# Four 512-wide attentions whose exponential is taken with keys on the partitions, and weight loads that are issued first

## Chip, cores and metric

The kernel runs on all 8 NeuronCores of one Trainium2 chip. Each core does an eighth of the batch with the same instruction stream. The metric is device time in microseconds (us) of the slowest core, the median of the runs shown. The chip has two dies of four cores (0 to 3 and 4 to 7).

## The reference, cut to what matters

Activations `x` are 64 sequences of 64 tokens of 128 features. Four pairs of a gated attention and a gated feed-forward follow one another:

```
x = x + tanh(g_xattn[0]) * L0_xattn(ctx, layernorm(x), mask, ...)   # 8 heads of 16, keys and values of ctx
x = x + tanh(g_ffn[0])   * L0_ffn(layernorm(x), ...)                # two layers: causal attention, 8 heads of 64, gated FFN
x = x + tanh(g_xattn[1]) * L1_xattn(...)                            # projection plus picked patches
x = x + tanh(g_ffn[1])   * L1_ffn(...)                              # top 2 of 8 experts
x = x + tanh(g_xattn[2]) * L2_xattn(...)                            # 8 heads of 16, keys and values of ctx
x = x + tanh(g_ffn[2])   * L2_ffn(...)                              # ternary weights, 8-bit activations
x = x + tanh(g_xattn[3]) * L3_xattn(...)                            # 16 heads of 8
x = x + tanh(g_ffn[3])   * L3_ffn(...)                              # ternary weights and a convolution of 3 taps
```

Each attention is `softmax(q k^T + mask) v` over 64 keys. The mask of `L0_xattn` and `L2_xattn` is one of keys, that of the two `L0_ffn` layers is causal:

```
sim = jnp.einsum('bhwid,bhwjd->bhwij', bq, bk)
mask = (i < j) | (i > j + WINDOW) | (j == -1)
sim = jnp.where(mask, -jnp.finfo(sim.dtype).max, sim)
attn = jax.nn.softmax(sim, axis=-1)
out = jnp.einsum('bhwij,bhwjd->bhwid', attn, bv)
```

## The kernel before, in words

A core holds 8 sequences as four tiles (0 to 3) of 128 rows, that is two sequences of 64 tokens per tile. Everything stays on the chip from the first load to the last store. The four tiles are independent of one another and go through the same stages. On each engine a generator per tile yields one stage at a time, and a written-out string of digits (`ORDER`) says whose stage comes next on that engine; a dot is a stage done once (weights, masks, constants). So the order of work is fixed in advance on every engine, and an engine that waits for one tile's data also holds up the other tiles' work behind it. PSUM banks come from a written-out table too (`BANK_TABLE`). A third one (`WARM_TABLE`, 256 in all) puts matmuls on a tile of zeros ahead of some TensorE stages; they do no part of the computation (`still`, L1479).

The stage names that matter: `l0a` is the attention of `L0_xattn`, `l0f0` and `l0f1` are the two layers of `L0_ffn`, `l2a` is the attention of `L2_xattn`, `l3a` that of `L3_xattn`. `_kv` and `_qk` are projections, `_wo` the output projection, `_hid` the hidden layer. In an attention of `l0a`, `l0f0`, `l0f1` and `l2a`, all scores of a tile are 128 queries by 8 heads times 64 keys, 512 columns, and go this way:

- TensorE writes the mask into two PSUM banks with two matmuls of 256 columns in bf16 (L1525, L1596), and adds `q k^T` with the queries on the partitions (L1535: 4 matmuls 64x64x256; L1604: 16 matmuls 64x64x64, in the four quadrants of the array in turn).
- VectorE reduces the maximum per query and head (L1173), then subtracts it from the scores, PSUM to SBUF (L1176).
- ScalarE takes the exponential, SBUF to SBUF (L882).
- TensorE transposes the result with four transposes (`turn_many`, L1499), and ScalarE copies it from PSUM to SBUF (`move`, L866, 128x512).
- TensorE multiplies with the values (L1547, L1760), whose last column of ones gives the sum; VectorE divides (L1185, L1188).

The values are needed in both halves of the partitions, so a pair of DMAs copies half of them: from ScalarE's queue in `l0a` (L942, L943), from SyncE's queue in `l0f0` and `l0f1` (L583, L584).

SyncE issues the groups of loads `FIRST` at once. The groups `REST` come in the written-out order between the copies of values: `w_o`, `w_10`, `w_2`, `lens`, then `kept` (a split bias goes to DRAM, after VectorE made it), `ctx`, `w_qkv1`, `fetched` (waits for `kept`, and brings the bias back as rows), then the other weights. ScalarE's queue issues the groups `BESIDE`, `xin1` (three of the four tiles of x) among them. `ctx` is needed by `patch_sq` on ScalarE (L842).

## Time and profile before

| | |
|---|---|
| median of 3 runs | 231.8 us (231.45 to 232.69) |
| the profiled execution | 233.93 us |
| its slowest core, core 4, first to last instruction | 232.2 us |
| its other cores | 222.9 to 229.2 us |
| TensorE matmuls busy | 207.3 us (89%) |
| of that, matmuls on zeros | 38.1 us |
| VectorE, ScalarE, GpSimd busy | 172.0, 125.5, 88.1 us |

The profile is that of one execution, of its slowest core, and other cores can be asked for. Engines are PE (TensorE matmul), PEld (its weight loads), DVE (VectorE), ACT (ScalarE), POOL (GpSimd), SP (SyncE). A PE record is one pass of an instruction: an fp32 matmul has two records, a transpose or a bf16 matmul has one. Rows of merged instructions give the start, the time from the start of the first to the end of the last, and the count.

### The profile page before, as it was taken

What the parts mean: (1) busy time and instruction counts of PE and PEld (TensorE: products, weight loads), DVE (VectorE), ACT (ScalarE), POOL (GpSimd) and SP (SyncE); (2) the same over time, 40 slices, a digit from 0 to 9 for tenths busy, and PEclk for the clock granted to TensorE, in tenths of its full rate; (3) what the DMA queues carried; (4) which work ended last, traced back from release to release, by engine and by line L of the source; (5) the groups of instructions that cost most, each with busy time, mean ns of one, the idle gap of its engine ahead of it and who ended that gap; (6) DMA issues with size and microseconds to landing.
All of it is one profiled execution on the core that took longest, in us unless ns stands there. A gap on an engine that the chain in (4) does not pass through costs nothing.

```text
span 232.2 us, 5899 instructions; the slowest of 8 cores (222.9 to 232.2 us)
## 1 busy us (share of the span) xinstructions
PE 207.3 (89%) x2269; PEld 149.0 (64%) x2272; DVE 172.0 (74%) x508; ACT 125.5 (54%) x262; POOL 88.1 (38%) x161
## 2 busy tenths in 40 slices
PE   5799999874959999997999999997779899999994
PEld 2576765453848998644789988565655666675343
DVE  1377879984743774899777568989988989658763
ACT  2134535644427457586563614375795569764373
POOL 7577125894035487689901023401601000002000
PEclk9999999999597999999999999999999999999999
DMA  4911002985880000012300014300176000000001
GB/s 105 274 36 16 3 0 52 210 214 114 293 188 3 4 0 3 0 23 68 86 12 3 1 35 120 126 3 3 32 170 165 0 3 0 3 3 0 4 0 45
DMA packets 18599, 14.02 MB, mean 60 GB/s; under 512 B 12226, under 2 KB 16007, under 8 KB 18443
## 3 DMA queue, kind: packets, MB, share of 16 engines
q1 hardware_dynamic: 15695, 13.28, 21.8%
q10 hardware_dynamic: 2876, 0.37, 1.0%
q8 instruction: 18, 0.29, 0.5%
q14 instruction: 10, 0.08, 0.1%
HBM read 12.18 MB, written 0.28 MB: 54 GB/s over the span
## 4 chain that ended last, share of the span: by engine, by line
PE 70%; ACT 8%; issue 6%; DMA 5%; DVE 4%; SPq 2%; POOL 2%; POOLq 1%
PE ps_all L1499 9%; PE ps_all L1479 9%; DMA ctx_s<-in_ctx 5%; PE ps_all L1651 5%; PE ps_all L1849 5%; PE ps_all L1574 4%; PE ps_all L1800 4%; PE ps_all L1491 4%; PE ps_all L1624 4%; PE ps_all L1547 3%; PE ps_all L1604 2%; PE ps_all L1535 2%; ACT wide_b L928 2%; PE ps_all L1818 2%; PE ps_all L1588 2%
## 5 line engine op out<-in xcount | busy, mean ns | idle before, releaser
L619 POOL TENSOR_TENSOR rstd<-mv,minus_half 128x1 f32<-128x1 f32 x40 | 22.3, 560 | 60.7 <-DVE mv L1151 41.6
L1479 PE MATMUL ps_all<-still 128*128 128x256 bf16 x256 | 38.1, 281 | 3.2 <-ACT wide_a L866 1.8
L1479 PEld LDWEIGHTS ps_all<-still 128*128 128x128 bf16 x256 | 24.2, 101 | 16.7 <-issue 8.5
L1173 DVE TENSOR_REDUCE mx<-ps_all 128x8 f32<-128x512 f32 (+1 forms) x24 | 20.7, 868 | 13.4 <-PE ps_all L1604 7.2
L866 ACT COPY wide_a<-ps_all 128x512 f32<-128x512 f32 (+1 forms) x24 | 17.1, 726 | 20.4 <-PE ps_all L1499 17.5
L1499 PE MATMUL ps_all<-ident,wide_b 128*128 128x128 f32 x128 | 20.5, 293 | 4.3 <-issue 2.9
L619 POOL TENSOR_TENSOR wide_a<-wide_a,wide_b 128x512 f32<-128x512 f32 x16 | 22.3, 1414 | 4.8 <-DVE wide_b L1241 4.4
L1499 PEld LDWEIGHTS ps_all<-ident,wide_b 128*128 128x128 f32 x128 | 15.1, 150 | 8.6 <-issue 4.6
L866 ACT COPY wide_c<-ps_all 128x128 f32<-128x128 f32 (+2 forms) x24 | 11.6, 498 | 12.5 <-PE ps_all L1499 5.3
L882 ACT ACTIVATE wide_b<-wide_b 128x512 f32<-128x512 f32 (+1 forms) x20 | 14.3, 717 | 4.7 <-DVE wide_b L1176 4.7
L1176 DVE TENSOR_TENSOR wide_b<-ps_all,mx 128x512 f32<-128x512 f32 (+1 forms) x20 | 15.7, 796 | 0.5
L1574 PE MATMUL ps_all<-w_qkv,qt 128*128 128x512 f32 x32 | 15.2, 597 | 0.2 <-issue 0.2
L866 ACT COPY ht<-ps_all 128x128 f32<-128x128 f32 x20 | 5.1, 267 | 15.1 <-PE ps_all L1491 12.9
L1491 PE MATMUL ps_all<-ident,y 128*128 128x128 f32 x40 | 11.1, 297 | 1.6 <-DVE y L1157 1.6
L1651 PE MATMUL ps_all<-ht,w 128*128 128x128 f32 x96 | 12.5, 279 | 0.0
L895 ACT ACTIVATE wide_c<-ps_all 128x1024 f32<-128x1024 f32 x8 | 8.2, 1026 | 6.8 <-PE ps_all L1574 6.8
L1651 PEld LDWEIGHTS ps_all<-ht,w 128*128 128x128 f32 x96 | 11.4, 192 | 0.0
L1849 PE MATMUL ps_all<-w_conv,wide_c 128*64 128x512 f32 x48 | 11.2, 601 | 0.1
L737 POOL MEMSET wide_c<- 128x4 f32 x4 | 0.4, 101 | 27.6 <-DVE mv L1151 27.6
L1241 DVE TENSOR_TENSOR wide_b<-ps_all,turn 128x512 f32<-128x512 f32 x16 | 10.2, 681 | 0.0
L1227 DVE TENSOR_REDUCE den_and_least<-wide_c 128x16 f32<-128x1024 f32 x8 | 9.7, 1216 | 0.5 <-ACT wide_c L895 0.5
L1604 PE MATMUL ps_all<-wide_a 64*64 64x64 f32 x256 | 6.7, 246 | 3.6 <-issue 2.2
(254 smaller groups left out, 502.5 us busy)
## 6 DMA issues: line engine op xcount, KB each, us to landing
w_qkv<-in_w_qkv SPq DMA_DIRECT2D x2, 768.0 KB, 11.0
w<-in_w SPq DMA_DIRECT2D x3, 384.0 KB, 8.0
wide_c<-wide_c SPq DMA_DIRECT2D x16, 64.0 KB, 2.7
raw<-in_tern SPq DMA_DIRECT2D x1, 1024.0 KB, 8.2
wide_a<-in_k SPq DMA_DIRECT2D x4, 256.0 KB, 2.9
wide_a<-in_k SPq DMA_DIRECT2D x8, 128.0 KB, 2.9
v_pad<-in_v SPq DMA_DIRECT2D x8, 128.0 KB, 3.2
conv_rep<-in_conv_w SPq DMA_DIRECT2D x1, 768.0 KB, 7.8
```

The costliest lines, as they stand in the source:

```text
L619: return gp.tensor_tensor(o, a, b, op)
L866: a.copy(to, of).then_inc(*done(name))
L882: a.activation(of[:, s, 0:width], of[:, s, 0:width], ACT.Exp, scale=scale).then_inc(*done(f"{n}_exp"))
L1173: v.tensor_reduce(most, of, AX.X, ALU.max).then_inc(*done(f"{n}_max"))
L1176: tt(to, of, bc(most, 3, of.shape[3]), ALU.subtract).then_inc(*done(f"{n}_sub"))
L1479: mm(ps_all[:, bank, 0:STILL], still[:, 0:P], still[:], start=True, stop=True)
L1491: nc.tensor.transpose(ps(name, 0, P), of, ident[:]).then_inc(*done(name))
L1499: m = nc.tensor.transpose(ps(name, c * P, P), of[:, c * P:c * P + P], ident[:])
L1574: m = mm(ps(f"{n}_qk", q * BANK, BANK), hs, w_qkv[:, L, q * INNER:q * INNER + INNER], start=True, stop=True)
L1604: m = mm(ps_all[64 * b:64 * b + 64, bank_of(f"{n}_sc", i) + h2, c * ROW:c * ROW + ROW], wide_a[r, s, col:col + 64], wide_a[r, s, BANK + co ...
L1651: m = mm(ps(f"{n}_hid", half * BANK + c * P, P), w_1[:, L, half, c, :], ht[:, s, :], start=False, stop=(c == FFC - 1))
L1849: m = mm(ps_all[64 * b:64 * b + 64, bank_of("l3f_hid", i), :], xt[:, s, b, tap:tap + ROW], w_conv[:, tap, :], start=False, stop=(tap == 2))
```

## The change

In the four 512-wide attentions (`l0a`, `l0f0`, `l0f1`, `l2a`), the scores of a tile are computed twice. The first time they are as before, and VectorE only reduces their maximum, with its sign turned. The second time (`_by`) they have the keys on the partitions: mask first, then 16 matmuls 64x64x64. Then (`_less`) TensorE adds the negative maximum to each column: the column of maxima, repeated 64 times, is the stationary operand, the identity the moving one; 8 matmuls of 128 rows, 64 columns out and 128 moving columns in `l0a` and `l2a`, 16 matmuls 64x64x64 in the layers. ScalarE takes the exponential from PSUM and writes it as the operand of the value matmul. The subtraction on VectorE, the four transposes and the copy on ScalarE are gone. A second causal mask (`later`) is made.

In the second part, the groups `lens`, `ctx`, `w_o`, `w_10`, `w_2` move into `FIRST`. The order strings, the banks and the table of matmuls on zeros (175 in place of 256) are written anew. L3's attention and the rest of the computation stay.

```diff
-        FIRST = ("w_src", "ctx_t0", "xin0", "w_first", "ctx_t1", "ctx_t2", "w_qkv0", "turning")
+        FIRST = ("w_src", "ctx_t0", "xin0", "w_first", "ctx_t1", "ctx_t2", "w_qkv0", "turning", "lens", "ctx", "w_o",
+                 "w_10", "w_2")
-        REST = ("w_o", "w_10", "w_2", "lens", "ctx", "w_qkv1", "w_11", "w_ends", "experts", "tern", "taps",
-                "b_t1", "w_third")
+        REST = ("w_qkv1", "w_11", "w_ends", "experts", "tern", "taps", "b_t1", "w_third")
...
+                def exps_by_key(n, to, of, scale=1.0):
+                    yield f"{n}_exp"
+                    use(*((LN_SET, EXP_SET) if n[:2] == "l0" else (EXP_SET, LN_SET)))
+                    tile(f"{n}_less")
+                    a.activation(to, of, ACT.Exp, scale=scale).then_inc(*done(f"{n}_exp"))
...
-                    yield from exps(n, BANK)
-                    yield from move(f"{n}_pt", f"{n}_pts", wide_a[:, s, 0:BANK], ps(f"{n}_pt"))
+                    yield from exps_by_key(n, wide_a[:, s, 0:BANK].rearrange("p (c b q) -> p b c q", c=4, b=2),
+                                           pair_of_banks(f"{n}_by", 256).rearrange("p b (c q) -> p b c q", c=4))
...
+                def most_of(n, of, at=0):
+                    most = mx[:, s, at, :].rearrange("p (a b) -> p a b", a=of.shape[1])
+                    yield f"{n}_max"
+                    tile(f"{n}_sc")
+                    v.tensor_reduce(most, of, AX.X, ALU.max, negate=True).then_inc(*done(f"{n}_max"))
...
+                def masks_by_key(n, masks):
+                    take(f"{n}_by")
+                    settle(pe, "pe_waits")
+                    for half in range(2):
+                        for m in range(2):
+                            mm(ps_all[64 * m:64 * m + 64, bank_of(f"{n}_by", i) + half, 0:256].rearrange("p (c q) -> p c q", c=2),
+                               mask_rows(masks, i), bc(row_sel[:], 1, 2), start=True, stop=False)
+                def scores_by_key(n, q, part):
+                    settle(pe, "pe_waits")
+                    for c in range(4):
+                        for b in range(2):
+                            for m in range(2):
+                                r = slice(64 * (c // 2), 64 * (c // 2) + 64)
+                                key, col = 256 * b + 128 * (c % 2) + 64 * m, (c % 2) * P + 64 * b
+                                n_mm = mm(ps_all[64 * m:64 * m + 64, bank_of(f"{n}_by", i) + c // 2, col:col + 64],
+                                          part[r, key:key + 64], q[r, 64 * b:64 * b + 64], start=False, stop=False)
+                def less_most64(n):
+                    yield f"{n}_less"
+                    tile(f"{n}_max")
+                    tile(f"{n}_by")
+                    settle(pe, "pe_waits")
+                    for c in range(4):
+                        for m in range(2):
+                            h = 2 * c + m
+                            n_mm = mm(ps_all[64 * m:64 * m + 64, bank_of(f"{n}_by", i) + c // 2, (c % 2) * P:(c % 2) * P + P],
+                                      mx[:, s, 0, h:h + 1].to_broadcast([P, 64]), ident[:], start=False, stop=(c % 2 == 1))
...
-                    yield from turn_many(f"{n}_exp", f"{n}_pt", wide_b[:, s, 0:BANK], 4)
+                    yield f"{n}_by"
+                    take(f"{n}_by")
+                    settle(pe, "pe_waits")
+                    for b in range(2):
+                        mm(pair_of_banks(f"{n}_by", 256)[:, b], ident_bf[:], bc(later[:], 1, 4), start=True, stop=False)
+                    settle(pe, "pe_waits")
+                    for c in range(4):
+                        for b in range(2):
+                            for h2 in range(2):
+                                r = slice(64 * h2, 64 * h2 + 64)
+                                col = c * P + 64 * b
+                                m = mm(ps_all[64 * h2:64 * h2 + 64, bank_of(f"{n}_by", i) + b, c * ROW:c * ROW + ROW],
+                                       wide_a[r, s, BANK + col:BANK + col + 64], wide_a[r, s, col:col + 64],
+                                       start=False, stop=False)
+                    m.then_inc(*done(f"{n}_by"))
+                    yield from less_most(n)
```

The new order strings are told by what they make of the order on an engine. SyncE's queue, from the tenth entry on, before (L583 and L584 are the copies of values of `l0f0`, `w` is `w_10` and `w_2`, `behind` and `of_tile` belong to `lens`):

```order
L583 DMA wide_c<-wide_c 64x4x64
L584 DMA wide_c<-wide_c 64x4x64
L543 DMA w_o<-in_w_o 128x1024
L543 DMA w<-in_w 128x768 x2
L543 DMA lens_i<-in_lens_t 64x128
L543 DMA behind<-in_behind 128x256
L543 DMA of_tile<-in_of_tile 128x512
L556 DMA bias_dram<-bias_h 128x3x23
L543 DMA ctx_s<-in_ctx 128x4x256
L543 DMA w_qkv<-in_w_qkv 128x1536
L564 DMA rows<-bias_dram 3x2688
```

The same queue now, from the thirteenth entry on; seven more entries, the last of them the 1 MB of `tern`, stand between the last row and the first copy of values:

```order
L541 DMA ctx_s<-in_ctx 128x4x256
L541 DMA w_o<-in_w_o 128x1024
L541 DMA w<-in_w 128x768 x2
L541 DMA w_qkv<-in_w_qkv 128x1536
L554 DMA bias_dram<-bias_h 128x3x23
L541 DMA w<-in_w 128x768
L562 DMA rows<-bias_dram 3x2688
```

All the bulk loads up to `tern` have moved ahead of every copy of values of the layers.

TensorE at the very start, before (`ctx_t,w_src` and the two rows behind it are the keys and values of one tile, `ident,y` the transpose that needs the normalised x):

```order
L1870 MATMUL ps_all<-mask_all,ones 128x512
L1479 MATMUL ps_all<-still 128x256 x5
L1673 MATMUL ps_all<-ctx_t,w_src 128x128 x2
L1675 MATMUL ps_all<-w_src,ctx_t 128x128 x2
L1680 MATMUL ps_all<-first_bias,ones 128x128
L1479 MATMUL ps_all<-still 128x256 x9
L1491 MATMUL ps_all<-ident,y 128x128
```

And now:

```order
L1755 MATMUL ps_all<-w_src,ctx_t 128x128 x2
L1760 MATMUL ps_all<-first_bias,ones 128x128
L1956 MATMUL ps_all<-mask_all,ones 128x512
L1753 MATMUL ps_all<-ctx_t,w_src 128x128 x2
L1755 MATMUL ps_all<-w_src,ctx_t 128x128 x2
L1760 MATMUL ps_all<-first_bias,ones 128x128
L1492 MATMUL ps_all<-still 128x256 x2
L1753 MATMUL ps_all<-ctx_t,w_src 128x128 x2
L1755 MATMUL ps_all<-w_src,ctx_t 128x128 x2
L1760 MATMUL ps_all<-first_bias,ones 128x128
L1504 MATMUL ps_all<-ident,y 128x128 x2
```

Three tiles' keys and values stand ahead of the first transpose of y, where one did; twelve matmuls on zeros stand ahead of the rows shown.

TensorE in the attention of `l0f0`, before (L1588 are the transposes of queries and keys, L1596 and L1604 mask and scores, L1499 the transposes of the exponentials, L1547 the value matmuls):

```order
L1588 MATMUL ps_all<-ident,wide_b 128x128 x8
L1479 MATMUL ps_all<-still 128x256 x8
L1596 MATMUL ps_all<-causal,ident_bf 128x256 x2
L1604 MATMUL ps_all<-wide_a 64x64 x16
L1878 MATMUL ps_all<-tri,lens 128x64
L1499 MATMUL ps_all<-ident,wide_b 128x128 x8
L1479 MATMUL ps_all<-still 128x256 x2
L1588 MATMUL ps_all<-ident,wide_b 128x128 x8
L1547 MATMUL ps_all<-wide_c,wide_a 64x65 x16
L1479 MATMUL ps_all<-still 128x256 x4
L1547 MATMUL ps_all<-wide_c,wide_a 64x65 x16
```

The same place now (L1677 and L1684 are mask and scores by key, L1600 the negative maximum, L1612 the value matmuls):

```order
L1653 MATMUL ps_all<-ident,wide_b 128x128 x8
L1677 MATMUL ps_all<-later,ident_bf 128x256 x2
L1684 MATMUL ps_all<-wide_a 64x64 x16
L1976 MATMUL ps_all<-w_experts,ones 128x136
L1600 MATMUL ps_all<-ident,mx 64x64 x16
L1661 MATMUL ps_all<-causal,ident_bf 128x256 x2
L1669 MATMUL ps_all<-wide_a 64x64 x16
L1677 MATMUL ps_all<-later,ident_bf 128x256 x2
L1684 MATMUL ps_all<-wide_a 64x64 x16
L1612 MATMUL ps_all<-wide_c,wide_a 64x65 x16
L1677 MATMUL ps_all<-later,ident_bf 128x256 x2
L1684 MATMUL ps_all<-wide_a 64x64 x16
```

The scores by key of one tile stand where the matmuls on zeros and the transposes stood; between the rows shown there is no matmul on zeros.

## Rows read from the trace of the kernel before

**Rows 1.** Spans and granted clock of three of the cores

```profile
core 2: 229.2 us, clock 0.970
core 4: 232.2 us, clock 0.976
core 5: 222.9 us, clock 1.000
```

**Rows 2.** The span of core 4 in 40 slices, 5.8 us each

```profile
PEclk9999999999597999999999999999999999999999
DMA  4911002985880000012300014300176000000001
```

**Rows 3.** Core 4, TensorE from 53 to 72 us

```profile
55.14 0.34 PE L1604 MATMUL ps_all<-wide_a 64*64 64x64 f32 x6 [0.98 <-ACT wide_a L866]
57.65 1.11 PE L1604 MATMUL ps_all<-wide_a 64*64 64x64 f32 x26 [2.17 <-issue]
69.71 0.81 PE L1499 MATMUL ps_all<-ident,wide_b 128*128 128x128 f32 x6 [2.94 <-issue]
```

**Rows 4.** Core 4: first projection of `l0f1`; core 5: its gap, the same projection

```profile
90.79 1.88 PE L1574 MATMUL ps_all<-w_qkv,qt 128*128 128x512 f32 x4
...
61.89 0.81 PE L1499 MATMUL ps_all<-ident,wide_b 128*128 128x128 f32 x6 [1.25 <-issue]
...
81.44 1.02 PE L1574 MATMUL ps_all<-w_qkv,qt 128*128 128x512 f32 x2
```

**Rows 5.** Core 4: the load of `ctx` in the chain that ended last

```profile
41.76 11.81 DMA ctx_s<-in_ctx
```

**Rows 6.** Core 2, TensorE at the start

```profile
12.32 0.45 PE L1491 MATMUL ps_all<-ident,y 128*128 128x128 f32 x1 [3.43 <-DVE y L1157]
12.57 2.13 PE L1479 MATMUL ps_all<-still 128*128 128x256 bf16 x9
```

**Rows 7.** Core 4, three stretches: length, busy PE, PEld, DVE, ACT, POOL; clock, DMA

```profile
12.00:30.00 18.00, 17.76 (x222) 13.02 (x221) 14.87 (x51) 8.90 (x20) 8.69 (x20) 1.00 0.08 13
96.00:120.00 24.00, 21.62 (x290) 14.30 (x291) 21.06 (x33) 16.33 (x31) 17.12 (x17) 1.00 0.19 45
150.00:168.00 18.00, 15.31 (x177) 10.73 (x176) 16.69 (x67) 11.87 (x23) 5.13 (x10) 1.00 0.04 9
```

**Rows 8.** The matmuls on zeros (L1479) alone, the same stretches

```profile
12.00:30.00 18.00, 0.78 (x6) 0.30 (x4) 1.00 0.08 13
96.00:120.00 24.00, 4.28 (x30) 2.79 (x30) 1.00 0.19 45
150.00:168.00 18.00, 5.64 (x46) 4.42 (x47) 1.00 0.04 9
```

**Rows 9.** Groups of instructions, shapes apart: busy us, mean ns of one

```profile
L1176 DVE TENSOR_TENSOR wide_b<-ps_all,mx 128x512 f32<-128x512 f32 x16 | 11.0, 690 | 0.5
L882 ACT ACTIVATE wide_b<-wide_b 128x512 f32<-128x512 f32 x16 | 10.1, 631 | 4.7 <-DVE wide_b L1176 4.7
L866 ACT COPY wide_a<-ps_all 128x512 f32<-128x512 f32 x16 | 9.1, 587 | 17.5 <-PE ps_all L1499 17.5
```

**Rows 10.** Core 4, TensorE in the attention of `l0f0`

```profile
50.10 0.38 PE L1596 MATMUL ps_all<-causal,ident_bf 128*128 128x256 bf16 x2
50.40 0.69 PE L1604 MATMUL ps_all<-wide_a 64*64 64x64 f32 x32
51.03 0.39 PE L1596 MATMUL ps_all<-causal,ident_bf 128*128 128x256 bf16 x2
```

**Rows 11.** The chain that ended last: start, us, what

```profile
115.86 0.59 PE ps_all L1499 x4
151.79 1.85 PE ps_all L1479 x16
157.78 0.59 PE ps_all L1760 x16
215.27 2.73 PE ps_all L1849 x12
```

More of the change, by code:

```diff
@@ new lines @@
+l0f0_ot 5120 1 l0f0_ots
+l0f0_wo 3102 1 l0f0_y1
+l0f0_sh 7756 1 l0f0_y
+l0f0_lt 0330 1 l0f0_lts
+l0f0_hid 5320 2 l0f0_gated
+l0f0_out 7542 1 l0f0_x
+l0f1_yt 6127 1 l0f1_hs
+l0f1_qk 5006 2 l0f1_turned
+l0f1_v 7423 1 l0f1_vs
+l0f1_qkt 2064 2 l0f1_qts
+l0f1_sc 2406 2 l0f1_max
+l0f1_by 6002 2 l0f1_exp
+l0f1_pv 2541 2 l0f1_o
+l0f1_ot 3547 1 l0f1_ots
+l0f1_wo 6407 1 l0f1_y1
+l0f1_sh 3700 1 l0f1_y
+l0f1_lt 7622 1 l0f1_lts
+l0f1_hid 1444 2 l0f1_gated
+l0f1_out 6311 1 l0f1_x
+l1a_yt 3703 1 l1a_ht
+l1a_out 6736 1 l1a_x
@@ new lines @@
+l1f_yt 2267 1 l1f_ht
+l1f_lg 0104 1 l1f_o
+l1f_ot 6150 1 l1f_ots
+l1f_out 5535 1 l1f_x
+l2a_yt 3227 1 l2a_ht
+l2a_sc 4466 2 l2a_max
+l2a_by 0202 2 l2a_exp
+l2a_pv 5566 1 l2a_o
+l2f_qt 6706 1 l2f_qts
+l2f_hid 5212 1 l2f_pre
+l2g_qt 1376 1 l2g_qts
+l2g_out 2026 1 l2g_x
+l3a_yt 7031 1 l3a_ht
+l3a_qkv 4420 2 l3a_part l3a_vs
+l3a0_sc 0600 2 l3a0_sub
+l3a1_sc 3424 2 l3a1_sub
+l3a0_pt 5266 2 l3a0_pts
+l3a0_pv 7366 1 l3a0_os
+l3a1_pt 0620 2 l3a1_pts
+l3a1_pv 3253 1 l3a1_os
+l3a_tt 3416 1 l3a_o
+l3a_ot 7540 1 l3a_ots
@@ L266 @@
+l0f1_sh 0 2 0 0
+l1f_lg 0 1 0 0
+l1f_ot 1 0 1 0
+l1f_out 2 2 0 0
+l2a_by 0 0 0 2
+l2f_qt 1 0 0 4
+l2f_hid 1 13 0 12
+l2g_qt 0 6 0 0
+l3a_yt 0 3 0 16
+l3a_qkv 1 0 0 0
+l3a0_sc 1 0 8 0
+l3a0_pv 0 0 2 0
+l3a1_pt 0 1 0 0
+l3a1_pv 0 0 5 0
+l3a_out 0 0 0 4
+l3f_qt 0 0 2 0
+l3g_qt 0 0 5 0
+l3g_out 0 2 0 0
 """
@@ L548, in load_rest @@
             def load_rest():
-                for n, group in enumerate(REST[:4]):
+                for n, group in enumerate(REST[:1]):
                     yield f"rest{n}"
```

268 lines of the change are left out of this document (114 added, 154 removed).

## The prediction, made before the changed kernel was run

> **What bounds the kernel now.** I read the spans of the cores first. They run the same program, and yet core 5 ends after 222.9 us and core 4 after 232.2 us [rows 1]. So about 9 us of the number that counts are not in the plan of the work but in what disturbs one core. Core 4's profiled execution took 233.93 us, 1.7 more than its span; the median of the runs is 231.8, so the sum is made against 233.93 and 2.1 us are taken off at its end.
>
> Where does core 4 lose the 9 us? The slices show two things that coincide: DMA engines nearly full from the seventh to the twelfth slice, and in the twelfth to fourteenth slice a TensorE clock below 1 [rows 2]. In that stretch TensorE idles 0.98 us for a copy of ScalarE, then 2.17 us in the middle of 16 matmuls and later 2.94 us in the middle of four transposes [rows 3]. The two long gaps wait for no semaphore (the program has none between matmuls of one group), so I take them for late instructions, whose fetches share the DMA engines with the bulk loads; that is an inference. Core 5 has a gap at the same transposes, of 1.25 us [rows 4], and no drop of the clock. The first projection of `l0f1` then starts at 90.79 us on core 4 and at 81.44 on core 5 [rows 4]: 9.35 us, all of the difference between the two spans. Ahead of it in core 4's chain stands the load of `ctx`, 11.81 us, issued at 41.76 behind the other loads [rows 5]; ScalarE's `patch_sq` waits for it in order, with the copies for TensorE behind.
>
> Core 2 (229.2 us) lost its 6 us at another place: TensorE waits 3.43 us for the first y, and the next nine matmuls on zeros take 2.13 us, 0.24 us each, twice the 0.116 us of such a matmul in the chain later (1.85 us for 16) [rows 6, 11]: it is at 1.2 GHz after the pause.
>
> On an undisturbed core the work itself is the bound, and it is shared. From 12 to 30 us TensorE is busy 17.76 of 18 us, with only 0.78 on zeros [rows 7, 8]: this is `l0a`, and TensorE is the bound. From 96 to 120 us TensorE has 21.62 of 24, of which 4.28 on zeros, and VectorE 21.06. From 150 to 168 us, around `l2a`, TensorE has 15.31 of 18 with 5.64 on zeros, and VectorE 16.69: there VectorE is the bound [rows 7, 8].
>
> **The change, part by part.** *Removed, 16 times (4 attentions, 4 tiles):* the subtraction, 0.69 us on VectorE; the copy, 0.59 us on ScalarE; four transposes, 0.59 us in the chain [rows 9, 11]. In all 11 us of VectorE, 9.4 us of ScalarE. The exponential stays, 0.63 us [rows 9], and from PSUM it lies between that and the copy from PSUM, 0.59 us: nothing.
>
> *Added on TensorE:* the mask by key. Two such matmuls take 0.30 us from start to start (50.10 to 50.40); by key in `l0a` and `l2a` they are four of half the width, which is 0.3 if halves overlap and 0.6 if not; I take 0.3. Scores by key, 16 matmuls 64x64x64: the same shape takes 0.63 us now (50.40 to 51.03) [rows 10], but there four quadrants of the array follow one another, and here only two at a time. The upper end is the row that uses two halves, 0.59 us for 8 matmuls, so 1.18 for 16 [rows 11]; nearest is the first, and I take 0.8. The negative maximum in the layers: 16 matmuls 64x64x64 over four quadrants, 0.63. In `l0a` and `l2a`, 8 matmuls of 128 rows, 64 columns out and 128 moving: the convolution has 6 with 512 moving columns in 2.73 us, 0.114 us per 128, so 0.9; at least 0.59 [rows 11].
>
> Per tile the layers get 0.3 + 0.8 + 0.63 - 0.59 = 1.1 us more of TensorE (bounds 0.9 to 1.5), `l0a` and `l2a` 0.3 + 0.8 + 0.9 - 0.59 = 1.4 us (0.9 to 2.1). All 16: 20 us. The matmuls on zeros fall from 256 to 175, 81 x 0.116 = 9.4 us less. So TensorE is asked for some 11 us more in all. Three rows of the program show how it is paid.
>
> *`l0a`, 4 x 1.4 = 5.6 us.* No cover: TensorE is full, and matmuls on zeros make up 0.78 us. The new order puts two more tiles' keys and values ahead of the first y, where TensorE had zeros to multiply; but all other work is pushed behind the scores. VectorE's shorter way gives little back, as it is not the bound. I take 4 us longer (range 1 to 7).
>
> *`l0f0` and `l0f1`, 4 x 1.1 = 4.4 us each.* From 96 to 120 us, 4.28 us of zeros and 2.38 us of idle TensorE are the cover, 6.7 us; if that cover is already needed to bridge waits, the 4.4 are paid. Against that, one tile's way from maximum to weights loses 0.69 + 0.59 + 0.59 and gains 0.63, 1.2 us shorter, and VectorE has 2.8 us less per layer. I take 0 for both (range -4 to +5).
>
> *`l2a`, 4 x 1.4 = 5.6 us.* Cover: 5.64 us of zeros and 2.69 idle. VectorE, the bound, loses 4 x 0.69 = 2.8 us. I take -2.5 (-3 to 0).
>
> *The loads.* Five groups move from the middle (`ctx` is issued at 41.76 us [rows 5]) to the start. There they run behind everything that the first stages need and on the same queue, so no load needed earlier comes later. `ctx` is there long before `patch_sq`, the copies of values find a free queue, and the gap on core 5 goes: -1.5 us on an undisturbed core (0 to -2.5). What comes in exchange: the DMA engines, nearly full now in the second slice alone at the start [rows 2], take over about half of the six full slices of the middle, and so stay full to some 25 or 30 us (an estimate), while the copies of `l0a` (L942) and the instructions of a full TensorE are fetched. If the fetches are late there as they were at 55 and 67 us, a part of the disturbance moves instead of leaving.
>
> The undisturbed core: 222.9 + 4 + 0 - 2.5 - 1.5 = 222.9, unchanged. The slowest core: now 9.3 us above it. The stall at 55 to 75 us needs the burst and goes; the early kind (core 2: 6.3 us above core 5) can stay, and the busier TensorE makes a pause less likely to reach it. I take 5 us, half of what core 4 has. Span 227.9, plus 1.7, minus 2.1: **227.5 us**, 1.9% below 231.8.
>
> One price is left that the groups above hold only in part. Two mask matmuls over the whole array take 0.30 us up to the first matmul on a quarter of it [rows 10], where two matmuls of the same 256 columns take 0.23 in a row of equals [rows 11]: 0.07 us for the passage from whole to quartered array. The new stages make up to two more such passages per tile and attention, 32 x 0.07 = 2.2 us if nothing hides them, and the time is then 229.7 us. I keep it for the upper half of the forecast case. The Trainium skill, "TensorEngine Tiling (Array Packing)", Key Properties, has a rule for this: changing the tiling mode drains TensorE. By that rule the passages cost at every place and the 2.2 us belong into the sum; the trace agrees that they cost something.
>
> **Rivals.**
>
> *TensorE decides everywhere.* The 20 us of new matmuls are not covered, since the matmuls on zeros that are left stand at other places, and the removed work of VectorE and ScalarE was beside. For it: at the place shown in the layers no zeros are left between the rows, TensorE at 89% busy. Against it: 9.4 us of zeros do go. The layers then cost +4 each less the 1.2 of the shorter way, `l0a` +6: 222.9 + 6 + 5.6 - 1 - 1.5 = 232, plus 4.6 for slowest core and overheads: 236.6 us, slower. It decides once more than some 11 of the 20 us are uncovered.
>
> *The disturbance moves.* The early stages run under full DMA engines; a gap of 2 to 3 us there drops the clock, and the full `l0a` runs at 1.2 GHz for some us, as on core 2. Then the slowest core keeps 9 us and the time is 222.9 + 9.3 + 1.7 - 2.1 = 231.8 us, no change. For it: core 2's and core 4's losses are both under full DMA. Against it: three tiles' keys and values bridge the wait for y.
>
> *The loads give all and the attention too.* No disturbance over 2 us is left, and the layers gain 1.2 us each: 222.9 + 1 - 2.4 - 2.5 - 1.5 = 217.5, plus 2 - 0.4: 219 us.
>
> *The change of loads does nothing,* as the gaps are not theirs: the span of core 4 stays, 231 to 232 us. It falls into the second case.
>
> **Numbers.** Forecast case (224 to 230): 0.42. All gains (below 224): 0.18. Disturbance moves or loads do nothing (230 to 233.5): 0.22. TensorE decides (above 233.5): 0.18. Less than half a per cent, 1.2 us, is no difference that the measurement tells. Faster, below 230.6: 0.42 + 0.18 + a little of the third, 0.62. Same, up to 233: 0.17. Slower: 0.21. Leaving one in ten at either side, the range is 220 to 236 us; the forecast case's own is 224 to 230.
>
> **What would show it.** Right: granted clock 1 on all cores past 40 us, no gap over 1 us in the middle of a group after 40 us, spans of the cores within 5 us; `patch_sq` waits for nothing. The first projection of `l0f0`'s fourth tile comes some 4 us later, `l2a`'s stretch is shorter. TensorE's busy time near 213 us on the slowest core. New matmuls at 0.8, 0.63 and 0.9 us per group. Wrong: scores by key above 1.1 us; `l0f` stretches longer by over 3 us with TensorE full; a clock below 1 between 12 and 40 us on several cores.

## The result: 253.0 us against 231.6, and the profile after

The changed kernel takes 253.04 us in the median of 4 runs (251.20 to 274.35), the kernel before 231.62 beside it: 1.0875 times as long (95% interval 1.0785 to 1.0964). The prediction said 227.5 us, in a range of 220 to 236. The measured time is 21 us above the kernel before and lies outside the range. The profiled execution took 251.96 us, with core 0 the slowest. In some executions of any kernel one die runs at a lower clock and takes some per cent longer (the one of 274.35 us is such), so medians here are over all executions, and ratios with their intervals over the others.

The spans of all cores, to be read against [rows 1]:

```profile
core 0: 250.2 us, clock 0.959
core 1: 245.4 us, clock 0.979
core 2: 248.8 us, clock 0.951
core 3: 246.6 us, clock 0.955
core 4: 240.8 us, clock 0.979
core 5: 249.1 us, clock 0.959
core 6: 248.6 us, clock 0.955
core 7: 247.4 us, clock 0.976
```

Two things stand in it. The best core went from 222.9 to 240.8 us, 17.9 more. And the worst is again 9.4 us above the best, as it was 9.3 before. The slices of core 0 (6.3 us each), to be read against [rows 2], say where the second part is now:

```profile
PEclk9659998589999999999999999999999999999999
DMA  4995262000160000001200001700029700000001
```

The clock is low in the second and third slice and around the eighth, all ahead of `l0f0` or at its start, and nowhere later.

The best core is not an undisturbed one either. Its mean clock is 0.979, where core 5 before had 1.000. Its own slices (6.0 us each) have the clock low in the second and third and again in the thirteenth and fourteenth:

```profile
PEclk9779999999998899999999999999999999999999
```

For an undisturbed core one has to look at `burst_later`, an experiment further below: the same instructions, with one wait more on the load queue. Its best core has

```profile
core 3: 237.1 us, clock 1.000
```

So some 14.2 of the 17.9 us are no disturbance, give or take a us or two (the best core of the kernel before has 221.1 to 223.7 us in other executions), and the other 3.7 are.

**Where the best core's 17.9 us went.** Marks in the program divide the span into stages: the first projection of `l0f0`, that of `l0f1`, the last matmul of `l1a`, the projection of the values of `l3a` and its last matmul. Each mark is the mean of the four tiles' starts, as the tiles come in another order now. The first two marks of core 4, as the timeline of TensorE has them:

```profile
40.24 1.88 PE L1639 MATMUL ps_all<-w_qkv,qt 128*128 128x512 f32 x4
43.81 1.95 PE L1639 MATMUL ps_all<-w_qkv,qt 128*128 128x512 f32 x4 [0.71 <-ACT qt L898]
47.88 1.88 PE L1639 MATMUL ps_all<-w_qkv,qt 128*128 128x512 f32 x4
50.95 1.88 PE L1639 MATMUL ps_all<-w_qkv,qt 128*128 128x512 f32 x4
...
93.72 1.94 PE L1639 MATMUL ps_all<-w_qkv,qt 128*128 128x512 f32 x4
97.44 1.88 PE L1639 MATMUL ps_all<-w_qkv,qt 128*128 128x512 f32 x4
101.81 1.88 PE L1639 MATMUL ps_all<-w_qkv,qt 128*128 128x512 f32 x4
105.83 1.96 PE L1639 MATMUL ps_all<-w_qkv,qt 128*128 128x512 f32 x4
```

The means are 45.7 and 99.7. Done in the same way for all kernels of this study, in us:

| kernel, core | to `l0f0` | to `l0f1` | to `l1a` | `l1`, `l2` | `l3a` | rest | span |
|---|---|---|---|---|---|---|---|
| before, 5 (best) | 36.3 | 51.4 | 45.0 | 40.1 | 26.5 | 23.6 | 222.9 |
| before, 4 (worst) | 36.9 | 60.0 | 45.0 | 40.1 | 26.5 | 23.6 | 232.2 |
| after, 4 (best) | 45.7 | 54.0 | 49.5 | 40.8 | 26.8 | 24.0 | 240.8 |
| after, 0 (worst) | 55.6 | 52.3 | 50.1 | 40.7 | 26.8 | 24.6 | 250.2 |
| `more_zeros`, 4 | 41.7 | 54.9 | 49.9 | 44.8 | 26.5 | 23.6 | 241.3 |
| `no_by_key`, 1 | 41.9 | 45.7 | 45.3 | 36.4 | 26.8 | 23.0 | 219.2 |
| `burst_later`, 3 | 44.5 | 51.7 | 49.2 | 40.7 | 26.8 | 24.1 | 237.1 |
| `old_plan`, 3 | 44.0 | 60.8 | 51.5 | 47.7 | 26.5 | 23.6 | 254.2 |

On the best core the first two columns grew by 12.0 us together (they belong together, since the new order runs `l0a` of all tiles ahead of any `l0f0`), the third by 4.5, `l1` and `l2` by 0.7, the rest by 0.7. On core 3 of `burst_later` the same are 8.5, 4.2, 0.6 and 0.8. In the kernel before and in the changed one the third, fourth and fifth columns differ by at most 0.9 us between the eight cores. Whatever sets one core apart from another happens in the first two, but for up to 1.9 us in the rest.

**The new work by its rows.** TensorE on core 4, first in `l0a`, then in `l0f0`; columns are start, length, line, shapes, count, with two records for each fp32 matmul:

```profile
20.91 0.41 PE L1559 MATMUL ps_all<-row_sel,rows 128*64 128x256 bf16 x4
21.25 0.98 PE L1570 MATMUL ps_all<-qt,wide_a 64*64 64x64 f32 x32
22.16 0.39 PE L1538 MATMUL ps_all<-rows,row_sel 128*128 128x256 bf16 x2
...
24.32 1.97 PE L1584 MATMUL ps_all<-ident,mx 128*64 128x128 f32 x32
26.21 0.49 PE L1767 MATMUL ps_all<-ht,w_first 128*128 128x128 f32 x2
...
60.92 0.38 PE L1677 MATMUL ps_all<-later,ident_bf 128*128 128x256 bf16 x2
61.23 1.15 PE L1684 MATMUL ps_all<-wide_a 64*64 64x64 f32 x32
62.30 0.50 PE L1976 MATMUL ps_all<-w_experts,ones 128*128 128x136 f32 x2
...
68.82 0.69 PE L1600 MATMUL ps_all<-ident,mx 64*64 64x64 f32 x32
69.44 0.66 PE L1512 MATMUL ps_all<-ident,wide_b 128*128 128x128 f32 x4
```

From start to start: masks by key 0.34 and 0.31 us, scores by key 0.91 in `l0a` and 1.07 in the layers (I took 0.8), the maximum 1.89 / 2 = 0.95 and 0.62. Less the 0.59 of the transposes that is 1.61 and 1.41 us per tile and attention, 24 us in all where I had 20.

The busy time of TensorE closes the account. The rows are those of core 5 before and of core 3 of `burst_later`, both at clock 1.000:

```profile
PE 202.6 (91%) x2272; PEld 144.4 (65%) x2272; DVE 171.6 (77%) x508; ACT 125.8 (56%) x262; POOL 88.2 (40%) x161
...
PE 219.5 (93%) x3071; PEld 157.3 (66%) x3071; DVE 161.1 (68%) x492; ACT 116.5 (49%) x246; POOL 89.2 (38%) x164
```

TensorE is busy 16.9 us more, not far from the 24 of new work less 9.4 of matmuls on zeros that went. Its idle time fell by 2.7 us only, from 20.3 to 17.6. That leaves the 14.2 us.

The stretches that answer to [rows 7, 8], on core 4, `l0a`, `l0f1` and `l2` (length, busy us of PE, PEld, DVE, ACT, POOL; granted clock, DMA share, GB/s), and below them the matmuls on zeros alone:

```profile
20.00:40.00 20.00, 19.90 (x402) 15.24 (x403) 10.88 (x44) 5.75 (x15) 5.02 (x15) 1.00 0.43 112
105.00:130.00 25.00, 24.82 (x578) 18.83 (x581) 14.87 (x25) 10.80 (x21) 14.84 (x14) 1.00 0.12 25
160.00:178.00 18.00, 17.24 (x295) 11.96 (x293) 12.22 (x48) 8.73 (x16) 4.49 (x9) 1.00 0.06 14
...
20.00:40.00 20.00, 0.87 (x5) 0.55 (x5) 1.00 0.43 112
105.00:130.00 25.00, 2.37 (x17) 1.50 (x17) 1.00 0.12 25
160.00:178.00 18.00, 3.12 (x21) 1.95 (x21) 1.00 0.06 14
```

TensorE is busy in 0.96 to 1.00 of all three, VectorE has 0.54 to 0.68 of the stretch where it had 0.8 to 0.9. The balance between the two engines, which the kernel before had, is gone.

The removed work did go, too: VectorE has only the maximum left, ScalarE only the exponential, at the price that I had given it (0.63 against 0.60 us here):

```profile
L1180 DVE TENSOR_REDUCE mx<-ps_all 128x8 f32<-128x512 f32 x16 | 10.9, 689 | 13.5 <-PE ps_all L1669 7.3 <-PE ps_all L1548 6.1
...
L891 ACT ACTIVATE wide_a<-ps_all 128x512 f32<-128x512 f32 x8 | 4.7, 602 | 6.5 <-PE ps_all L1600 6.4
```

Both now wait for TensorE.

**The slowest core.** Seven of the eight cores now stop at one or both of the same two places. On core 0:

```profile
4.74 0.71 PE L1753 MATMUL ps_all<-ctx_t,w_src 128*128 128x128 f32 x4 [0.94 <-DMA ctx_t<-in_ctx_t]
9.23 1.22 PE L1753 MATMUL ps_all<-ctx_t,w_src 128*128 128x128 f32 x4 [2.06 <-DMA ctx_t<-in_ctx_t]
...
34.90 0.68 PE L1570 MATMUL ps_all<-qt,wide_a 64*64 64x64 f32 x16 [1.16 <-issue]
...
41.66 0.56 PE L1612 MATMUL ps_all<-wide_c 64*64 64x17 f32 x14 [1.54 <-issue]
...
43.89 0.80 PE L1792 MATMUL ps_all<-w_first,ht 128*128 128x128 f32 x2
```

The first two rows are waits for the contexts `ctx_t`, which the new order wants earlier; with the second of them the clock falls for the first time, in the second and third slice. Such waits stay when three of the early loads are late again (1.8 us on core 2 of `loads_back`). The next two rows are stops in the middle of a group, with no semaphore to wait for, of the kind of [rows 3]; then a matmul that took 0.49 us on core 4 takes 0.80, so TensorE is at 1.2 GHz. From 40 to 52 us, cores 0, 4 and 5 (length, busy us of each engine with counts, granted clock, DMA share, GB/s):

```profile
40.00:52.00 12.00, 10.46 (x47) 7.19 (x43) 5.54 (x21) 0.95 (x4) 2.11 (x6) 0.57 0.01 1
...
40.00:52.00 12.00, 11.19 (x41) 5.39 (x40) 11.40 (x23) 6.74 (x18) 6.89 (x11) 1.00 0.00 1
...
40.00:52.00 12.00, 11.98 (x64) 8.21 (x63) 6.17 (x24) 1.21 (x5) 2.11 (x6) 0.53 0.01 1
```

The other five have 0.57 to 0.64. Only core 4 has 1.00, and only core 4 had no such stop up to there. A granted clock of 0.57 of full speed means 1.2 GHz for nearly all of the 12 us, and TensorE is busy in 9.7 to 12 of them. What runs ahead of it is a second bunch of loads that I had overlooked. The queue's timeline on core 4 shows it: with the dots of the new SyncE order ahead of the first tile's copy, the ternary weights go out at 32 us, in the middle of `l0a`.

```profile
32.11 0.43 SPq L541 DMA_DIRECT2D raw<-in_tern  x1
```

**A stop without bulk loads.** All eight cores stop once more in the negative maximum of `l0f0` (L1600), for 0.58 to 1.68 us. The same stop is there in `burst_later`, 0.58 to 1.14 us. Core 4 of the changed kernel, which had been spared, has the longest, and the 16 records of L1704 behind it take 3.37 us, where 8 of the same take 1.09 a little later: this is its second fall of the clock. From 72 to 78 us the DMA engines of core 4 moved this and nothing else (the first row has 40 slices of 0.15 us):

```profile
76.39 0.33 PE L1600 MATMUL ps_all<-ident,mx 64*64 64x64 f32 x4 [1.68 <-issue]
...
DMA  0000000000000300000000000000000000000000
...
q8 instruction: 1, 0.02, 1.0%
```

One packet, of a queue whose kind is "instruction", at 74.0 us; TensorE stops at 74.7 and goes on at 76.4. It is so on every core of the changed kernel. There are 15 stops above 0.7 us without a semaphore, and each ends 2.2 to 2.6 us after such a packet of 16 KB starts; core 4 has only 25 of these packets in 240 us, most of them with no stop. So the stops go with this queue, and they don't need full DMA engines. That it brings TensorE's own instructions, as the prediction inferred, is likely but not shown.

### The profile page after: what moved, and what is told of

Its sections match the earlier page's. It is cut to its first block, busy times and chain, and to the rows that moved or that the text cites. A ratio compares the mean times of both kernels' runs of the same rounds, so it can differ in the third digit from the quotient of the medians.

```text
span 250.2 us, 7517 instructions; the slowest of 8 cores (240.8 to 250.2 us)
## 1 busy us (share of the span) xinstructions
PE 228.2 (91%) x3068; PEld 163.9 (66%) x3071; DVE 161.3 (64%) x492; ACT 116.5 (47%) x246; POOL 89.0 (36%) x164
## 4 chain that ended last, share of the span: by engine, by line
PE 67%; DVE 15%; ACT 9%; issue 4%; DMA 3%; SPq 1%; DVEq 0%; ACTq 0%
PE ps_all L1935 4%; PE ps_all L1512 4%; PE ps_all L1731 4%; PE ps_all L1492 3%; PE ps_all L1684 3%; PE ps_all L1584 3%; PE ps_all L1612 3%; PE ps_all L1704 3%; PE ps_all L1570 3%; PE ps_all L1504 3%; PE ps_all L1639 3%; DMA ctx_t<-in_ctx_t 3%; PE ps_all L1653 2%; DVE den_and_least L1242 2%; PE ps_all L1600 2%
## 5 line engine op out<-in xcount | busy, mean ns | idle before, releaser
L617 POOL TENSOR_TENSOR rstd<-mv,minus_half 128x1 f32<-128x1 f32 x40 | 22.4, 562 | 65.1 <-DVE mv L1159 37.1
L1492 PE MATMUL ps_all<-still 128*128 128x256 bf16 x175 | 28.3, 287 | 1.7 <-POOL still L620 1.1
L1492 PEld LDWEIGHTS ps_all<-still 128*128 128x128 bf16 x175 | 17.0, 104 | 10.4 <-issue 2.1
L867 ACT COPY wide_a<-ps_all 128x1024 f32<-128x1024 f32 (+1 forms) x16 | 12.7, 800 | 22.6 <-PE ps_all L1653 12.3
L1180 DVE TENSOR_REDUCE mx<-ps_all 128x8 f32<-128x512 f32 x16 | 10.9, 688 | 14.1 <-PE ps_all L1669 7.9
L1200 DVE RECIPROCAL rden<-ps_all 128x8 f32<-128x8 f32 x16 | 3.3, 206 | 17.4 <-PE ps_all L1612 15.0
L1504 PEld LDWEIGHTS ps_all<-ident,y 128*128 128x128 f32 x40 | 5.7, 148 | 7.9 <-issue 2.2
L1188 DVE TENSOR_REDUCE mx<-ps_all 128x8 f32<-128x1024 f32 x8 | 9.7, 1216 | 1.5 <-PE ps_all L1886 1.5
L891 ACT ACTIVATE wide_c<-ps_all 128x512 f32<-128x512 f32 x8 | 4.8, 597 | 12.1 <-PE ps_all L1584 12.1
L1639 PEld LDWEIGHTS ps_all<-w_qkv,qt 128*128 128x128 f32 x32 | 6.0, 208 | 6.3 <-issue 6.3
L1253 DVE TENSOR_TENSOR wide_a<-ps_all,turn 128x1024 f32<-128x1024 f32 x8 | 9.7, 1213 | 0.0
```

Of the source, the lines that this page charges most:

```text
L617: return gp.tensor_tensor(o, a, b, op)
L867: a.copy(to, of).then_inc(*done(name))
L1180: v.tensor_reduce(most, of, AX.X, ALU.max, negate=True).then_inc(*done(f"{n}_max"))
L1188: v.tensor_reduce(most, of, AX.X, ALU.max).then_inc(*done(f"{n}_max"))
L1492: mm(ps_all[:, bank, 0:STILL], still[:, 0:P], still[:], start=True, stop=True)
L1504: nc.tensor.transpose(ps(name, 0, P), of, ident[:]).then_inc(*done(name))
```

## The experiments

The theory to test, "work": what was added to TensorE is paid for, as it has no cover. Its rivals: "loads" (the early loads cost the 21 us) and "plan" (the new order of the engines does).

**`loads_first`**, the loads of the change in the kernel before:

```diff
-FIRST = (..., "w_qkv0", "turning")
+FIRST = (..., "w_qkv0", "turning", "lens", "ctx", "w_o", "w_10", "w_2")
-    sp: 0........1....23.02.13.201330211230
+    sp: .......0123.021320.133.0211230
```

> The kernel before with the loads of the change alone: five groups more at the start and the next ones ahead of the first copies of values, the order of every other engine as before. Theory 'work' (the new TensorE work makes the 21 us, the loads are a side matter): within 3 us of before, 229 to 234.5. Theory 'loads' (full DMA engines in the first 20 us make the contexts late, hold TensorE at 1.2 GHz and later take its instructions away): 238 us or more, with the first projection of l0f0's fourth tile 4 us or more later than before on every core. What my prediction on record said of it: 1.5 us less on an undisturbed core and up to 4 less on the slowest.

Measured: 235.16 us (231.36 to 242.97), the kernel before on that chip 235.3 (232.15 to 249.32): no difference to be seen, no ratio settled. The cores have 222.3 to 229.6 us. The stage to `l0f1` took 50.1 to 52.0 us on all of them, against 50.4 to 60.0 before, so the late stops did go, all but one of 1.60 us on core 1; the stage ahead of it, 36.7 to 43.4, is as uneven as it was. "Loads" alone falls, and so does most of my gain from them: the best core won 0.6 us, no more than such cores differ between executions.

**`loads_back`**, the changed kernel with its loads late:

```diff
-FIRST = (..., "turning", "lens", "ctx", "w_o", "w_10", "w_2")
+FIRST = (..., "turning", "lens", "ctx")
-    sp: .......2013.302120.312.1031230
+    sp: 2......0....13.30.21.203121031230
```

> The changed kernel with three of the five groups (w_o, w_10, w_2) and all later loads behind the first copies of values again; lens and ctx stay early, since the new order needs them there. Theory 'work': 248 to 254 us, within 3 of the changed kernel's 253 or a little less. Theory 'loads': the early stages lose their late contexts and clock drops; 243 us or less, and the slowest core within 4 us of the fastest.

Measured: 261.25 us, 1.120 (1.115 to 1.125). Both expectations missed, as the experiment made a new wait. TensorE on core 4, groups of waits (us, times, longest):

```profile
PE ps_all L1975 <- DMA w_b<-in_w_b: 8.7, 1, 8.7
PE ps_all L1660 <- ACT wide_a L866: 4.3, 1, 4.3
```

The new order wants the experts' weights in `l0f0`, and behind the first copies they are too late. So it leaves "loads" untested in the new order; `burst_later` below takes that up. What it still shows: to `l0f0` the cores need 46.0 to 50.8 us, where the changed kernel needs 45.7 to 57.5, and in the window of the clock above seven cores have 1.00 and one 0.86.

**`more_zeros`**, the kernel before with TensorE work added at the transposes:

```diff
+l0a_pt 14 14 14 14
+l0f0_pt 13 13 13 13
+l0f1_pt 13 13 13 13
+l2a_pt 14 14 14 14
```

> The kernel before with TensorE work added and nothing else: 13 matmuls on zeros (14 in l0a and l2a) ahead of each of the sixteen groups of four transposes of the weights, 216 x 0.116 us = 25 us of TensorE time, about what the scores by key, the masks by key and the maximum cost beside the transposes. Theory 'work': nearly all of what falls into l0a and the layers is paid, +14 to +22 us, so 246 to 254 us. Rival (the before kernel has room for it, as I had predicted): under +8 us, below 240.

Measured: 251.09 us, 1.075 (1.067 to 1.084). The best core takes 241.3 us, 18.4 more than 222.9 for 25.1 us added (TensorE is busy 22.4 us more, 225.0 against 202.6): three quarters or more are paid. In the table: 5.4 us of 6.5 in `l0a`, 3.5 of 6.0 in `l0f0` (4.5 against the 50.4 us of cores that had no stop there before), 4.9 of 6.0 in `l0f1`, 4.7 of 6.5 around `l2a`, the stretch that I had taken for VectorE's. "Work" holds, in the old order too.

**`quads`**, another order of the same 16 matmuls in `l0a` and `l2a`:

```diff
-for c in range(4):
-    for b in range(2):
-        for m in range(2):
+for at in range(8):
+    for m in range(2):
+        c, b = 2 * (at % 2) + at // 4, at // 2 % 2
```

> The changed kernel with the scores by key of l0a and l2a in another order: four matmuls in a row hit four different quarters of the array, where now row halves change only after eight. In the trace of the changed kernel 16 of these take 0.91 us, and 16 over four quarters, in the scores by query, 0.63. If the order of quarters sets the price: 0.65 us per group and 8 x 0.27 = 2.2 us of TensorE time less, of which l0a's 1.1 us are seen in the time if theory 'work' holds: 251 to 252.5 us. If it does not set the price: still 0.91 us, and no change in the time.

The group takes 0.63 us now, on core 7:

```profile
23.31 0.69 PE L1570 MATMUL ps_all<-qt,wide_a 64*64 64x64 f32 x32
23.94 0.39 PE L1538 MATMUL ps_all<-rows,row_sel 128*128 128x256 bf16 x2
```

So the order of quarters sets the price, 0.91 or 0.63 us. The stage of `l2` is 39.6 us on all eight cores against 40.7 and 40.8: 1.1 us, as expected for four groups. The time, 253.33 us (251.70 to 254.68), doesn't show it and misses the 251 to 252.5 expected: the first stage, 46.7 to 59.1 us by the core, hides it.

**`no_by_key`**, the changed kernel without the new TensorE work. One matmul of each group stays, and the exponential has the factor 0, so weights are all 1:

```diff
-for c in range(4): for b in range(2): for m in range(2):
+for c in (3,): for b in (1,): for m in (1,):
-a.activation(to, of, ACT.Exp, scale=scale)
+a.activation(to, of, ACT.Exp, scale=0.0)
```

> The changed kernel with the new TensorE work left out: of the 16 scores by key one matmul is left, of the 8 or 16 matmuls of the maximum one too; masks by key, the order, the banks, the zeros and the loads stay (the weights are then all equal, so this part of the computation is gone). By rows of the changed kernel 8 x (1.08 + 0.63) + 8 x (0.95 + 0.95) = 29 us of TensorE time, some 26 without what is left. Theory 'work': 18 to 22 us of it come back, 231 to 236 us. Theory 'plan' (the new order of the engines costs, whatever the work in it): 245 us or more. Theory 'loads': 245 or more too, as they stay.

Measured: 228.37 us, 0.971 (0.965 to 0.978) of the kernel before. By the medians 24.7 us came back. Best core against best core it is 21.6 (240.8 to 219.2), and TensorE's busy time fell by 20.6 (224.3 to 203.7). That is less busy time than the 26 us counted in the expectation, but all of it came back, and the time lies below the 231 to 236 expected: the work is paid in full. "Plan" falls as a cause: without the work (and without subtraction, transposes and copy) the new order is even faster than before.

**`old_plan`**, scores by key in the order of the kernel before, loads and zeros untouched:

```diff
-l0f0_sc 0466 2 l0f0_sub
-l0f0_pt 4206 1 l0f0_pts
+l0f0_sc 0466 2 l0f0_max
+l0f0_pt 2416 2 l0f0_pts
...
-yield from turn_many(f"{n}_exp", f"{n}_pt", wide_b[:, s, 0:BANK], 4)
+yield f"{n}_pt"
+...
+less_most(n)
```

> The kernel before with scores by key in all four attentions and nothing else: its own order on every engine, its loads and all its 256 matmuls on zeros; masks, scores and maximum by key stand where the four transposes stood, the exponential where the copy stood, in pairs of banks that are free then. Theory 'work': the TensorE time of it is added where TensorE is full, +14 to +20 us, 247 to 253 us. Theory 'plan': the change itself is cheap, and the new order is what costs: 240 us or less. By my prediction on record for the attention alone it would be 236 or less.

Measured: 266.23 us, 1.143 (1.138 to 1.148), 33 us above before and 13 above the changed kernel. Its best core has 254.2 us. The stages grew by 17 (first two), 6.5 and 7.6 us. Both expectations missed; "work" had only the direction. The new order, with its 81 matmuls on zeros fewer, is thus no cost but a saving. On that best core TensorE is busy 230.5 us, 27.9 more than before, where `more_zeros` made it 22.4: that is 5.5 of the 12.9 us by which it is dearer than `more_zeros`. The other 7.4 are idle TensorE. That fits its place, as here all of the work stands behind the maximum, in the way of each tile; no run separates that.

**`fewer_zeros`**, the kernel before without the 81 zeros of its layers, as many as the change drops:

```diff
-l0f0_yt 0 0 2 2
...
-l0f1_lt 1 0 0 1
```

> The kernel before with the 81 matmuls on zeros of the layers taken out, 9.4 us of TensorE time, as many as the change drops. If they are cover that new work can use (my prediction counted them as 9.4 us given back): TensorE's work was in their place, so 3 to 9 us faster than before. If they stand where TensorE waits anyway: no change, within 2 us. If they hold the clock and that is needed: slower by more than 3 us, with stretches at 1.2 GHz in the layers.

Measured: 233.07 us, 0.9975 (0.993 to 1.002): no change. `l0f1` took 43.7 to 45.8 us instead of 45.0. In the old order the 81 stand where TensorE waits anyway: their going gives nothing by itself. It does not say what they are worth where other work moves in.

**`burst_later`**, the changed kernel with one wait on the load queue ahead of its second bunch:

```diff
 for n, group in enumerate(REST[1:2], 1):
     yield f"rest{n}"
+    sp.wait_ge(signal("l0a_x", 3), reached("l0a_x", 3))
```

> The changed kernel with one wait more on the load queue: the second bunch of loads (w_11, the ends, the experts and the 1 MB of ternary weights), which fills the DMA engines from 26 to 37 us, starts after the last tile has left l0a. In the changed kernel TensorE stops 1.16 and 1.54 us in the middle of groups at 34.9 and 41.7 us on core 0 and then runs at 1.2 GHz until 51; core 4, without these, is 9.4 us shorter. If the bunch makes the stops: the spans of all cores between 238 and 244 us, time 240 to 246. If it doesn't: within 3 us of 253.

Measured: 247.13 us, 1.060 (1.053 to 1.067), 5.9 us less than the changed kernel and 1 above what was expected; the cores have 237.1 to 244.5. The window of the clock on core 0, the other seven alike in the clock:

```profile
40.00:52.00 12.00, 11.29 (x55) 6.69 (x52) 10.70 (x29) 4.91 (x14) 3.39 (x8) 1.00 0.53 151
```

All eight at 1.00, in place of one. The same order and the same matmuls: the second bunch in `l0a` made most of these stops, and the low clock behind them. Two cores still stop in `l0a`. One is the best core:

```profile
24.49 0.54 PE L1585 MATMUL ps_all<-ident,mx 128*64 128x128 f32 x5 [1.17 <-issue]
```

It keeps its clock of 1.000, so a stop alone does not decide the clock. Core 7 still has 0.968, with a wait of 1.15 us for `ctx_t` at the start: that kind is untouched.

**`both`**, `quads` and `burst_later` together:

```diff
+    sp.wait_ge(signal("l0a_x", 3), reached("l0a_x", 3))
+        c, b = 2 * (at % 2) + at // 4, at // 2 % 2
```

> The changed kernel with the two mends together: the second bunch of loads after l0a (it gave 247.1 by itself) and the scores by key of l0a and l2a over four quarters of the array in turn (0.27 us less per group, eight groups). If TensorE's time is what is paid: 247.1 less 1.1 in l0a and 1.1 in l1 and l2, 244 to 246 us. If the order of quarters gives nothing on the path: 247.

Measured: 248.34 us (242.41 to 250.77); the profiled execution took 242.41, with cores from 237.1 to 240.7 us. The 244 to 246 us expected were missed. `l2` has 39.6 us on all cores. The gains are seen in the stages, the median doesn't show more than `burst_later`'s: unresolved by the time.

**`new_plan_turns`**, the old attention in the new order, with the second bunch of loads late. In VectorE's string a second turn of the same tile, for the subtraction, is set in behind that for the maximum; in the table of banks:

```diff
-l0f0_sc 2005 2 l0f0_max
-l0f0_by 3426 2 l0f0_exp
+l0f0_sc 2005 2 l0f0_sub
+l0f0_pt 3426 1 l0f0_pts
```

> The order of the engines, the banks, the zeros and the loads of the changed kernel, the second bunch after l0a, but the attention of the kernel before: subtraction, exponential to SBUF, four transposes, copy; the stages that this needs more are set in by the times of the changed kernel's trace. Against 247.1 us with scores by key. With the new TensorE work left out the new order took 228.4 us, with 24.6 us less TensorE time on the path; four transposes less two to four mask matmuls add 16 x 0.25 = 4 us, and 11 us of VectorE come back. Theory 'work': 226 to 234 us, so about as fast as before or a little faster. If the new order needs the shorter way from maximum to weights: 236 or more.

Measured: 251.75 us, 1.085 (1.080 to 1.091); the expectation missed. Core 4's waits:

```profile
PE ps_all L1487 <- ACT wide_b L870: 15.7, 15, 2.2
```

The transposes wait 15 times for the exponential, 15.7 us in all. I had placed them by the times of another kernel, which is the likely reason. It says nothing on how the old attention would do in an order made for it; that stays open.

**`before_loads`** and **`before_gate`**, the kernel before with the early loads and the held second bunch, the first also without the layers' zeros:

```diff
-FIRST = (..., "w_qkv0", "turning")
+FIRST = (..., "w_qkv0", "turning", "lens", "ctx", "w_o", "w_10", "w_2")
+    sp.wait_ge(signal("l0a_x", 3), reached("l0a_x", 3))
-l0f0_yt 0 0 2 2
...
-l0f1_lt 1 0 0 1
```

> The kernel before with the loads of the change, their second bunch after l0a, and without the 81 matmuls on zeros of the layers; its attention and its order stay. The loads first took l0f0 to 50.1 to 52.0 us on all cores, where before two cores had 55 and 60; the zeros gave 0.4 to 1.3 us in l0f1. If that adds up: slowest core some 3 us shorter, 227 to 231 us against 231.6. If the first stage decides the slowest core (35.9 to 43.6 us in the kernel before, with either loads): no change within 0.5%.

Measured: 231.71 us in the median of 6 (227.79 to 237.06), where the kernel before has 232.63 on that chip; the ratio is 0.984 (0.978 to 0.990). The ratio rests on three executions of the six, and the median lies a little above the 227 to 231 us expected. Still, of all versions that leave nothing out, it is the only one whose interval lies below 1. The worst core of its profile has 227.1 us.

> The kernel before with the loads of the change and their second bunch held until the last tile has left l0a; all zeros stay. It parts what made the version without the layers' zeros 1.6% faster than before. If it is the hold on the second bunch: the same 1.2 to 2% faster here, 227 to 229.5 us. If the zeros of the layers are half of it (0.4 to 1.3 us of l0f1 by the stages): 0.8 to 1.2% faster. If the loads give nothing, as the loads first alone seemed to: within 0.5% of before.

Measured: 232.2 us, 0.9974 (0.992 to 1.003). So the held loads alone give nothing that can be told, the zeros alone neither, and the two together 1.6%. Whether that is their sum or partly chance is open.

## Why the prediction was wrong

**The step that failed is the cover.** The new work was set against matmuls on zeros, idle TensorE and VectorE's relief: 4.4 us in each layer set to 0, `l2a` to -2.5. On an undisturbed core the time grew by 14.2 us for 16.9 us more of busy TensorE; 2.7 us were covered. Two things were wrong in the cover.

*The zeros.* They fill waits, and where the wait stays nothing is gained by their going (`fewer_zeros`, no change). They are cover only as far as new work takes their place, and in `l0f1` it hardly does: the tables leave 24 of 34 there, 1.2 us less at 0.116 each, for the 4 x 1.41 = 5.6 us of new work. That makes 4.4, and the stage grew by 4.2 to 4.5. I had counted 4.28 us of zeros and 2.38 us of idle time in it as room. Of 25.1 us added to the kernel before, 18.4 were paid (`more_zeros`); for 20.6 us less of busy TensorE in the changed one 21.6 came back (`no_by_key`).

*`l2a` as VectorE's stretch.* [Rows 7] had VectorE at 16.69 of 18 us and TensorE at 15.31, and I read the higher one as the bound. `more_zeros` took 4.7 of 6.5 us there all the same. By the stages, the new order and VectorE's relief together gave 3.8 us (36.3 or 36.4 in `no_by_key` against 40.1), so there was some cover here; but the new work cost 4.4: +0.7 in place of -2.5.

**The size of the work** was the second miss: 24 us instead of 20. The scores by key are 1.07 us in the layers, near the upper bound that I had (1.18), and 0.91 in `l0a` and `l2a`. The Trainium skill, "TensorEngine Tiling (Array Packing)", Key Properties, says that different tiles can load weights and multiply in parallel. The trace agrees: 16 matmuls that go round four quarters take 0.63 us, the same 16 that change the row half once 0.91.

**By stages**, forecast against measured (rounded), on the best core and on core 3 of `burst_later`:

| | forecast | best core | undisturbed |
|---|---|---|---|
| `l0a` and `l0f0`, with the loads | +4 + 0 - 1.5 | +12.0 | +8.5 |
| `l0f1` | 0 | +4.5 | +4.2 |
| `l2a` | -2.5 | +0.7 | +0.6 |
| `l3` and the rest | 0 | +0.7 | +0.8 |
| sum | 0 | +17.9 | +14.2 |

The 2.2 us for passages from whole to quartered array, which the prediction kept aside, have no run of their own; the 24 us, counted from start to start, hold what such passages cost there.

**The disturbance.** I took 5 us above the best core; it stayed at 9.4. "The stall at 55 to 75 us needs the burst and goes" was half right: from `l0f0` on no core of the changed kernel is more than 3 us off another in a stage, but a stop of 0.58 to 1.68 us stays there on all eight without a burst. "Three tiles' keys and values bridge the wait for y" missed too: on core 0 they wait 0.94 and 2.06 us for their own contexts, and the clock falls with the second of these waits. I also misread [rows 2]: the DMA engines are full in five slices, the eighth to the twelfth, not in six, and the clock is low in the eleventh and thirteenth. What I missed is that the new order of SyncE also puts the later groups, the 1 MB of ternary weights among them, into `l0a`. I had counted "five groups", and expected DMA engines full up to 25 or 30 us; their share is 0.99 from 3 to 20 us on core 4, and 0.73 again from 28 to 37. "A part of the disturbance moves instead of leaving": nearly all of it moved, from the early `l0f0` of single cores to the `l0a` of seven.

**The rivals.** I treated them as one or the other. "TensorE decides everywhere" and "the disturbance moves" came true together: 222.9 + 17.9 + 9.4 = 250.2, and 1.8 around the span. The first of them gave 236.6 us, 232 of it for the best core, as it still let the slowest lose only 5 us and the shorter way and the loads give something back. Against its 232 the best core measured 240.8; the undisturbed one, 237.1, is 5.1 above it, a little in each stage. "The loads give all and the attention too" found nothing for it.

**What I had said would show it.** TensorE's busy time near 213 us: it is 228 on core 0. Scores by key below 1.1: 1.07, just. No gap over 1 us in the middle of a group after 40 us: there were such gaps on four of the eight cores. A clock below 1 between 12 and 40 us on several cores, named as a sign against me: there, and from 40 to 52 as well.

## What to carry to other kernels

Where an engine is busy nine tenths of a stretch, price work added to it as paid, and let only a run with idle work added at the same place (as `more_zeros`) argue otherwise: fillers that stand in a wait are a reserve only if the new work takes their very place, and a second engine that is busier on average does not make the first one free. When loads are moved, list every load that passes the stage, those behind the moved ones too, and look at what is in the DMA engines while small matmuls run. Before the best core is taken as undisturbed, look at its clock. Price rivals jointly when nothing makes them exclude each other.
